# A first norm without the idle product behind each unit's variances

## Chip, cores and metric

The kernel runs on one core of a Trainium2 chip. The metric is the device time of one execution in microseconds (us); of several executions the median is given.

## What is computed

Two layers work on an image batch `x` of 16 x 64 x 36 x 100 (images, channels, rows, columns) in float32. Cut to what matters here, the reference does this:

```python
x = x + _L0_conv_ref(_ln_c(x), L0_conv_w_d, L0_conv_w_u, L0_conv_w_r, L0_conv_w_l)
t = _to_tokens(x)
t = t + _L0_ffn_ref(_ln_t(t), ...)
x = _from_tokens(t, x)
x = x + _L1_conv_ref(_ln_c(x), ...)
t = t + _L1_ffn_ref(_ln_t(_to_tokens(x)), ...)

def _ln_c(v, eps=1e-06):
    m = jnp.mean(v, axis=1, keepdims=True)
    s = jnp.var(v, axis=1, keepdims=True)
    return (v - m) / jnp.sqrt(s + eps)
```

The convolutions are sweeps, in which each image row (then each column) needs the one before it. The first layer's second half routes tokens to experts, the second layer's is a recurrence over 3600 steps. So there are four norms over the 64 channels; the first, `_ln_c(x)` at the very start, is the stage that the change touches.

## The kernel before

The 128 partitions hold two halves of the batch times 64 channels. A norm is cut into 36 units (`UNITS`): four groups of images by nine chunks of four image rows each (`NG`, `NCH`). Each engine runs a list of its own, written out by hand, and the engines meet at semaphores; there is no scheduler. SP loads unit after unit from the input into a ring of three (`sp_norm`, L380) and issues the next load when TensorE has taken the means of a unit out of it.

For the first norm TensorE runs `pe_row_norm` with `i` = 0. Iteration n of its loop does, in this order:

- `spread_out(n - LAG)` (L576, through `spread_one`), with LAG = 12: for a unit of 12 iterations ago, two products that spread the inverse deviations over the channels. At the first unit of a group it waits for the group's reciprocals.
- `take_mean(n)` (L743): four products of 64x64 that subtract the channel mean from unit n. It waits for the load.
- `variances(n - 1)` (L568): four products per unit that average the squares over the channels. They are done for two units at a time, in the odd chunks of a group, and for the ninth chunk by itself.
- in the first norm alone, and from unit 8 on, an idle product behind the variances (`keep_clock`, L863): 512 columns of bfloat16 zeros by 32 columns of zero weights, into PSUM bank 5 (`SPARE`), from which nobody takes its result.

ScalarE squares each centred unit and copies it to the image (L1042, L1043), and takes a square root per group (L1053); VectorE takes a reciprocal per group (L1185) and multiplies the image by the spread values (L1254), from a bank each for the two halves. Ahead of the fourth group's spreads 14 more idle products stand in `spread_out`; the third norm (`pe_row_norm` with `i` = 2) uses the same functions, with mixing products (L710) in each unit and no idle product behind its variances. In the recurrence at the end there are thousands of idle products of 256 columns, from the same function; these stay.

The lines that issue the product behind the variances:

```python
if i == 0 and n >= 8:
    keep_clock(pe, 512, SPARE)
```

`variances` returns early in the even chunks but the last, so that the product is issued in 16 of the iterations.

Of the kernel before, what the change touches and what calls it, by code (L numbers as in the profile page):

```python
# [53 lines left out]
def metaformer(nc, x, conv_w, gate_w, gate_b, weight1, weight2, rnn_w, rnn_v, gamma, beta, out, t_dram, x1_dram, x2_dram):  # L54
# [5 lines left out]
    with ExitStack() as ctx:  # L60
# [226 lines left out]
        VAR, MIX, SPREAD32, SPARE = 3, (4, 5), (6, 7), 5  # L287
# [267 lines left out]
        def variances(pe, i, n, squares):  # L555

            st, g, k = ln[i], n // NCH, n % NCH
            if k % 2 == 0 and k < NCH - 1:
                return
            pe.wait_ge(st.squared, 2 * n + 2)  # L560
            if k == 1 and g:
                pe.wait_ge(st.std, g)
            for m in ((n - 1, n) if k % 2 else (n,)):
                km = m % NCH
                c0 = (190 if i == 3 else 126) - 2 * (km // 2)
                for h in range(2):
                    q = 2 * (km % 2) + h
                    pe.matmul(PS[VAR][32 * q:32 * q + 32, 0:CH], pick[:, c0:c0 + 32], squares[(2 * m + h) % len(squares)],  # L568
                              start=(km < 2), stop=(km >= NCH - 2)).then_inc(st.var, 1)
            if i == 0 and n >= 8:  # L570
                keep_clock(pe, 512, SPARE)

        def spread_one(pe, i, n, h, bank):
            st, g, k = ln[i], n // NCH, n % NCH
# [4 lines left out]
        def pe_token_norm(pe, i):  # L579
# [67 lines left out]
            if i == 1:  # L647
                for g in range(NG):
                    first = g * NCH
                    if g == 0:  # L650
                        move(first)
                    for n in range(first, first + NCH):
                        if n + 1 < first + NCH:
                            move(n + 1)
                        take_mean(n)
                        if n > first:
                            variances(pe, i, n - 1, token_squares)
                    variances(pe, i, first + NCH - 1, token_squares)
                    for n in range(first, first + NCH + 1):
                        if n < first + NCH:  # L660
                            spread_out(n)
                        if n > first:
                            logits(n - 1)
                    pooling(pe, g, lambda: move(first + NCH) if g + 1 < NG else None)
                return
            move(0)
            for n in range(UNITS + LAG):
                if LAG <= n:
                    spread_out(n - LAG)
                if n + 1 < UNITS:  # L670
                    move(n + 1)
                if n < UNITS:
                    centre_and_project(n, 0)
                if 0 < n <= UNITS:
                    variances(pe, i, n - 1, token_squares)
                if n < UNITS:
                    centre_and_project(n, 1)
# [184 lines left out]
        def keep_clock(pe, n, bank=2):  # L862
            pe.matmul(PS[bank][0:32, 0:n], idle[:, 0:32], idle[:, 0:n], start=True, stop=True)  # L863
# [610 lines left out]
```

## Time and profile before

| what | us or share |
|---|---|
| median of 3 runs | 4291.24 |
| lowest and highest of these | 4288.39 and 4291.58 |
| the profiled execution, its time | 4290.47 |
| its span, first to last instruction | 4288.7 |
| TensorE busy, share of the span | 97% |
| ScalarE, VectorE, GpSimd busy | 47%, 31%, 3% |
| mean granted clock of TensorE, share of full speed | 0.985 |

Shares are over the whole span; more than a third of it is the recurrence at the end. The first norm takes up some 125 us at the start, of which the span's first 25 us are setup and the first loads. In the views below PE is TensorE (matmul instructions), ACT ScalarE, DVE VectorE and SP the engine that issues most DMAs. An fp32 product appears as two instructions. The chain of work that ended last gives for each piece its start and its share of the time, which ends where the next piece starts; a row of the timeline gives an instruction's own length, in which the pipeline is included and by which neighbours overlap. The granted clock is a share of TensorE's full 2.4 GHz.

### The profile page before, as it was taken

Reading aid. Unit: us, or ns where it says so; the run is one execution under the profiler, and the core shown is the slowest. Engines: PE = TensorE matmul, PEld = TensorE weight load, DVE = VectorE, ACT = ScalarE, POOL = GpSimd, SP = SyncE. Lnnn points to the kernel's source line nnn. Section 1 sums busy time; section 2 is a strip of 40 time slices with the busy share of each in tenths; the row PEclk is TensorE's granted clock in tenths of the full one; section 3 lists DMA queues with packets and bytes.
Section 4 is the critical chain, followed back from the end, with each engine's and each line's share of the span. In section 5 each row is a group of like instructions: output and inputs, shape, how many; then the busy total and the mean of one; then the engine's idle time right before and its main releaser. Section 6 shows DMA issues by size and latency. Waiting matters only on the chain.

```text
span 4288.7 us, 139744 instructions
## 1 busy us (share of the span) xinstructions
PE 4153.7 (97%) x57258; PEld 3064.1 (71%) x57258; DVE 1330.5 (31%) x2528; ACT 2020.8 (47%) x8972; POOL 119.7 (3%) x243
## 2 busy tenths in 40 slices
PE   8999999998889999999998899999999999999999
PEld 2899999994452799999994366666666666666665
DVE  4555533334555655533335700000000000000000
ACT  5002344445545002344444366666666666666666
POOL 1000000000010000000000000000000000000000
PEclk9999999999999999999999899999999999999999
DMA  5000000003348100000005300000000000000000
GB/s 145 12 0 0 0 0 0 0 0 109 99 115 247 30 0 0 0 0 0 0 0 163 106 15 21 21 15 21 21 15 21 15 21 21 15 21 21 15 21 18
DMA packets 178402, 144.32 MB, mean 34 GB/s; under 512 B 110911, under 2 KB 177503, under 8 KB 178015
## 3 DMA queue, kind: packets, MB, share of 16 engines
q1 hardware_dynamic: 177486, 137.58, 12.3%
q8 instruction: 359, 5.88, 0.6%
q10 hardware_dynamic: 528, 0.63, 0.1%
q14 instruction: 29, 0.23, 0.0%
HBM read 79.19 MB, written 58.98 MB: 32 GB/s over the span
## 4 chain that ended last, share of the span: by engine, by line
PE 93%; DVE 3%; issue 2%; ACT 1%; SPq 0%; DMA 0%; ACTq 0%; POOL 0%; DVEq 0%; POOLq 0%; PEldq 0%
PE ps L944 23%; PE ps L794 21%; PE ps L772 18%; PE ps L863 16%; PE ps L858 3%; PE ps L576 3%; PE ps L568 1%; PE ps L587 1%; PE ps L597 1%; PE ps L743 1%; PE ps L611 1%; DVE rstd L1185 1%; PE ps L835 1%; PE ps L641 1%; PE ps L710 1%
## 5 line engine op out<-in xcount | busy, mean ns | idle before, releaser
L944 PEld LDWEIGHTS ps<-xl,vt 65*32 65x32 f32 x28800 | 1035.0, 108 | 718.8 <-ACT xl L1163 688.0
L1163 ACT ACTIVATE xl<-ps 64x8 f32<-64x8 f32 x7200 | 1180.2, 171 | 653.6 <-PE ps L944 650.0
L944 PE MATMUL ps<-xl,vt 65*32 65x8 f32 x28800 | 1421.4, 183 | 21.2
L863 PE MATMUL ps<-idle 128*32 128x256 bf16 (+1 forms) x5886 | 1373.2, 273 | 3.6 <-POOL ident L489 3.6
L794 PE MATMUL ps<-xl,taps 128*128 128x128 f32 (+2 forms) x7880 | 914.1, 279 | 4.7 <-DVE xl L1357 4.7
L794 PEld LDWEIGHTS ps<-xl,taps 128*128 128x128 f32 x7880 | 913.6, 191 | 5.5 <-issue 5.3
L772 PE MATMUL ps<-split 128*128 128x400 f32 x4140 | 781.1, 351 | 12.5 <-DVE split L1352 12.5
L772 PEld LDWEIGHTS ps<-split 128*128 128x128 f32 x4140 | 779.0, 190 | 16.3 <-issue 14.9
L1443 DVE TENSOR_TENSOR xl<-xl 64x320 f32<-64x320 f32 x180 | 125.2, 696 | 1709.5 <-PEq L948 1700.1
L1017 ACT ACTIVATE img<-xl 128x144 f32 x788 | 368.1, 467 | 546.9 <-DVE xl L1334 546.9
L863 PEld LDWEIGHTS ps<-idle 128*32 128x32 bf16 x5886 | 582.8, 99 | 24.9 <-issue 11.0
L1334 DVE SCALAR_TENSOR_TENSOR xl<-ps,img 128x144 f32<-128x144 f32 x788 | 323.3, 410 | 589.7 <-PE ps L794 589.7
L858 PE MATMUL ps<-xl 128*32 128x40 f32 x5792 | 358.0, 205 | 0.3 <-DVE vt L1435 0.3
L983 ACT ACTIVATE xl<-img 64x400 f32 (+1 forms) x68 | 36.6, 538 | 653.3 <-DVE split L1305 653.3
L1319 DVE SCALAR_TENSOR_TENSOR split<-ps,img 128x400 fp32r<-128x400 f32 x276 | 158.6, 575 | 298.3 <-PE ps L772 298.3
L858 PEld LDWEIGHTS ps<-xl 128*32 128x32 f32 x5792 | 218.6, 111 | 0.5 <-DVE vt L1435 0.5
L1305 DVE TENSOR_TENSOR split<-img,split 128x400 fp32r<-128x400 f32 x280 | 161.2, 576 | 37.5 <-DVE split L1349 0.7
L472 POOL COPY xl<-img 128x160 f32 (+1 forms) x181 | 84.9, 470 | 2890.6 <-PE ps L858 1728.2
L576 PE MATMUL ps<-rstd,spread 32*128 32x400 f32 x576 | 144.5, 580 | 16.8 <-DVE rstd L1185 15.3
L1321 DVE SCALAR_TENSOR_TENSOR img<-ps,img 128x400 f32 x276 | 155.9, 565 | 0.0
L576 PEld LDWEIGHTS ps<-rstd,spread 32*128 32x128 f32 x576 | 53.6, 194 | 106.1 <-issue 34.2
L1066 ACT ACTIVATE taps<-ps 128x400 f32<-128x400 f32 x144 | 72.8, 506 | 114.4 <-PE ps L612 74.5
(154 smaller groups left out, 1672.3 us busy)
## 6 DMA issues: line engine op xcount, KB each, us to landing
ring<-in_x_dram SPq DMA_DIRECT2D x144, 200.0 KB, 3.7
x_dram<-sums SPq DMA_DIRECT2D x144, 200.0 KB, 3.4
t_dram<-sums SPq DMA_DIRECT2D x72, 200.0 KB, 3.6
ring<-t_dram SPq DMA_DIRECT2D x72, 200.0 KB, 3.8
ring<-x_dram SPq DMA_DIRECT2D x72, 200.0 KB, 3.7
xl<-x_dram SPq DMA_DIRECT2D x45, 320.0 KB, 4.7
out_dram<-xl SPq DMA_DIRECT2D x45, 320.0 KB, 3.5
img<-in_L_ffn_weight_dram SPq DMA_DIRECT2D x4, 512.0 KB
```

The source lines that it names most:

```text
L576: pe.matmul(PS[bank][:, 0:CH], spread32[32 * q:32 * q + 32, p * 64:p * 64 + 128], rstd[32 * q:32 * q + 32, (g % 2) * CH:(g % 2 + 1) * CH], ...
L772: ins = pe.matmul(acc[:, :, j0:j1], taps_part[tap_part][:, t0:t0 + 128], line_pairs(h, line_part, j0 + d, j1 + d), start=(tap_part == line ...
L794: last = pe.matmul(acc[:, :, lo:hi], taps[:, (k * NO + d + 2) * 128:(k * NO + d + 3) * 128], column[h][:, :, lo + d:hi + d], start=(n == 0 ...
L858: last = pe.matmul(acc[c * 32:(c + 1) * 32, t0:t0 + FILL_T, :], wsc[1 - h][:, c * 32:(c + 1) * 32], stage[j][:, t0:t0 + FILL_T, :], start= ...
L863: pe.matmul(PS[bank][0:32, 0:n], idle[:, 0:32], idle[:, 0:n], start=True, stop=True)
L944: last = pe.matmul(PS[2 * s + h][c * 32:(c + 1) * 32, t * HB:(t + 1) * HB], vt[:, c * 32:(c + 1) * 32], prev, start=False, stop=True, skip ...
L1017: act.activation(column_at(l, h, x), column[h], ACT.Copy).then_inc(put_back[l][h], 1)
L1163: act.activation(yb[0:64, s % 2, h * HB:(h + 1) * HB, t], PS[s % 2 * 2 + h][0:64, t * HB:(t + 1) * HB], ACT.Sigmoid).then_inc(step_y[h][s ...
L1305: dve.tensor_tensor(line_pairs(h, 1), line, line_pairs(h, 0), ALU.subtract).then_inc(lo[l][h], 1)
L1319: dve.scalar_tensor_tensor(out=line_pairs(h, 0), in0=acc, scalar=0.0, in1=line, op0=ALU.max, op1=ALU.add).then_inc(hi[l][h], 1)
L1321: dve.scalar_tensor_tensor(out=line, in0=acc, scalar=0.0, in1=line, op0=ALU.max, op1=ALU.add).then_inc(state[l][h], 1)
L1334: dve.scalar_tensor_tensor(out=column[h], in0=acc, scalar=0.0, in1=column_at(l, h, x), op0=ALU.max, op1=ALU.add).then_inc(state[l][h], 1)
```

## The change

The call of the idle product in `variances` is taken out. All other idle products, those ahead of the fourth group's spreads among them, stay.

```diff
--- before
+++ after
@@ -567,8 +567,6 @@
                     q = 2 * (km % 2) + h
                     pe.matmul(PS[VAR][32 * q:32 * q + 32, 0:CH], pick[:, c0:c0 + 32], squares[(2 * m + h) % len(squares)],
                               start=(km < 2), stop=(km >= NCH - 2)).then_inc(st.var, 1)
-            if i == 0 and n >= 8:
-                keep_clock(pe, 512, SPARE)
 
         def spread_one(pe, i, n, h, bank):
             st, g, k = ln[i], n // NCH, n % NCH
```

TensorE's list of the program is 16 instructions shorter by it; the other engines' lists hold the same instructions in the same order.

## Rows read from the trace of the kernel before

**Rows 1.** The page: span, and the chain's shares by engine.
```profile
span 4288.7 us, 139744 instructions
...
PE 93%; DVE 3%; issue 2%; ACT 1%; SPq 0%; DMA 0%; ACTq 0%; POOL 0%; DVEq 0%; POOLq 0%; PEldq 0%
```

**Rows 2.** Groups of TensorE instructions, 25 to 107 us: count | busy us, mean ns.
```profile
L863 PE MATMUL ps<-idle 128*32 128x512 bf16 x16 | 6.7, 421 | 0.0
```

**Rows 3.** Busy time by stretch: length, engines' busy us; last PEclk, DMA share, GB/s.
```profile
34.10:40.93 6.83, 6.83 (x33) 1.68 (x33) 2.11 (x4) 3.38 (x8) 0.00 (x0) 0.50 0.29 75
40.93:61.41 20.48, 18.65 (x128) 5.80 (x128) 10.56 (x17) 12.22 (x29) 0.00 (x0) 1.00 0.57 156
61.41:75.06 13.65, 13.65 (x58) 3.30 (x54) 3.67 (x8) 6.64 (x16) 0.00 (x0) 0.50 0.35 92
75.06:109.19 34.13, 31.84 (x202) 10.37 (x202) 17.14 (x29) 19.71 (x47) 0.00 (x0) 1.00 0.41 109
```

**Rows 4.** Chain of waits, a pair at the high level: start us, us, what.
```profile
45.67 0.87 PE ps L576 x4
46.54 0.86 PE ps L743 x8
47.40 1.21 PE ps L576 x3
48.61 0.86 PE ps L743 x8
49.48 0.81 PE ps L568 x8
50.29 0.20 PE ps L863
```

**Rows 5.** Chain of waits, work at the low level.
```profile
40.35 0.41 PE ps L863
...
66.71 0.41 PE ps L863
67.11 1.63 PE ps L576 x4
68.75 1.54 PE ps L743 x8
...
73.46 1.49 PE ps L568 x8
74.95 0.32 PE ps L863
```

**Rows 6.** Chain of waits, first and last idle product of the 13 on it.
```profile
27.09 0.21 PE ps L863
...
105.68 0.21 PE ps L863
```

**Rows 7.** Timeline of TensorE at a group's wait: start, us, what [idle before <-releaser].
```profile
57.98 0.38 PE L863 MATMUL ps<-idle 128*32 128x512 bf16 x1
59.90 0.94 PE L576 MATMUL ps<-rstd,spread 32*128 32x400 f32 x4 [1.55 <-DVE rstd L1185]
```

**Rows 8.** Chain of waits in the third norm, variances and what follows them.
```profile
1342.84 0.81 PE ps L568 x8
1343.64 0.87 PE ps L576 x4
```

**Rows 9.** Waits of SP, 25 to 106 us: total us, times, longest.
```profile
SPq L380 <- PE ps L743: 41.1, 25, 4.7
```

**Rows 10.** Busy time by stretch, the third norm's stretches after its waits.
```profile
1324.34:1331.17 6.83, 6.83 (x36) 1.61 (x36) 3.42 (x7) 2.10 (x6) 0.00 (x0) 0.50 0.87 241
1355.06:1358.47 3.41, 3.41 (x28) 1.16 (x24) 2.41 (x5) 0.00 (x0) 0.00 (x0) 0.50 0.50 123
1385.78:1389.19 3.41, 3.41 (x28) 1.52 (x28) 2.11 (x4) 0.26 (x1) 0.00 (x0) 0.50 0.55 135
```

## The prediction

> **What bounds the kernel now.** I read the page first: TensorE makes up 93% of the chain of work that ended last [rows 1], so a TensorE instruction that leaves the chain shortens the run, unless something else already sets the pace beside it. Next I asked for TensorE's instructions between 25 and 107 us, the part of the first norm where the change lies. There are 16 idle products there [rows 2]. Their mean of 421 ns is not their price: it is the length of one instruction with its pipeline, and neighbours overlap. The price is the distance from the start of one piece of the chain to the start of the next, so the third view is the chain itself, once at the high and once at the low level of TensorE's clock [rows 4, 5]. The fourth view, busy time and granted clock by stretch, says where each level was granted: low (0.50, 1.2 GHz) from 34.10 to 40.93 and from 61.41 to 75.06 us, high (1.00, 2.4 GHz) in the stretches that follow these [rows 3].
>
> The stage is a repeating pair of units: spread, means, spread, means, variances, idle product. At the high level the pair without its product takes 0.87 + 0.86 + 1.21 + 0.86 + 0.81 = 4.61 us and the product 0.20 us more [rows 4]; at the low level, where spread and means again come twice each, it is 2 x 1.63 + 2 x 1.54 + 1.49 = 7.83 us, and the product took 0.41 us where it lay wholly there [rows 5]. TensorE goes from piece to piece with nothing between, so here it is the bound.
>
> **The change, part by part.** It takes out 16 products and nothing else: no wait, no increment, no DMA and no other engine's instruction goes or comes. The products write a PSUM bank that nobody reads, so nobody waits for them. What they cost is their own place in TensorE's order.
>
> Three of the 16 lie after the last means before a wait for the reciprocal. The one at 57.98 us is such a one: after it TensorE still sat idle for 1.55 us, until the reciprocal released the next spread at 59.90 [rows 7]. Taken out, it only makes that idle time longer. I cost these three at nothing; what hides them is the path over ScalarE's square root and VectorE's reciprocal, and if that cover were gone they would cost 0.20 us each, 0.6 us together.
>
> The other 13 stand on the chain, the first at 27.09 us and the last at 105.68 us [rows 6]. Ten of them lie at the high level, at 0.20 to 0.21 us [rows 4, 6]: 2.0 us. Two lie at the low level, at 0.41 us [rows 5]: 0.8 us. One lies across the rise of the clock, at 0.32 us [rows 5]. Sum: 2.0 + 0.8 + 0.3 = 3.1, with the hundredths 3.2 us.
>
> Bounds of this term: nothing, if all were hidden, and 16 x 0.41 = 6.6 us, if all lay on the chain at the low level. I take 3.2, since start-to-start times on the chain are the nearest rows there are.
>
> Is a product really in addition to the variances ahead of it? The third norm has the same code without the idle product. There the variances take 0.81 us and the next spread follows at once [rows 8], and in the first norm they also take 0.81 us and then comes the product with its 0.20 [rows 4]. So it is added in full. The Trainium skill (TensorE: Matmul & The Clock Gate, Part 3: Packing small matmuls) states a rule that speaks against this gain: products that fill different 32-column strips of the array run at the same time. The idle product fills the first strip and the last variance product ahead of it the fourth, so by that rule it would hide beside its neighbour, and the sum would be about zero, 4291.2 us. The rows above speak against it for this order of instructions.
>
> What runs into TensorE once it is quicker? The loads of the ring are issued by SP, and between 25 and 106 us SP waited 25 times for TensorE's means, 41.1 us in all [rows 9]: the input queue follows TensorE, and gets its orders earlier by the same 0.2 us. VectorE's scaling gates the second spread of a pair (1.21 us where the first takes 0.87 [rows 4]), but between that VectorE work and the product lie the means and variances, 1.67 us, so this wait neither grows nor shrinks.
>
> The second term is the clock, and it is the unknown one. One us at the low level costs (7.83 - 4.61) / 7.83 = 0.41 us, so the two low stretches, 6.83 + 13.65 = 20.48 us [rows 3], cost 8.4 us now. The change removes TensorE work of a quarter of the array's columns from just this stage. I take no change for the term. The reason is the third norm: it has no product with its variances (it has mixing products in their stead) and its three low stretches after the same waits last 6.83, 3.41 and 3.41 us [rows 10], no longer than here. The other side: the stretches could go, a gain of up to 8.4 us, or reach on to the next wait for the reciprocal, which is the second rival.
>
> The profiled execution took 4290.47 us with a span of 4288.7 us [rows 1]: 4290.5 - 3.2 = 4287.3 us. The median of the three runs shown is 4291.24, 0.8 us higher; I forecast against the median: 4291.2 - 3.2 = **4288.0 us**, 0.07% less. A measurement of this kernel can tell about 0.2% from no change, 8.6 us, so this forecast is "no change".
>
> **The rivals.**
> First, the products are hidden after all: each spread starts when something else lets it, and the wait moves to where the product was. For it: the second spread of a pair already waits for VectorE. Against it: the spread right behind the product is the other one, with 0.87 us and no wait [rows 4]. Time: 4291.2 us. Chance 0.12.
>
> Second, and on the slower side: without the product the clock comes back later. TensorE falls to the low level after a wait for the reciprocal, and has to work its way up with fp32 products on parts of the array. For it: in the first low stretch a product (at 40.35 us, 0.41 us long) ended just ahead of the rise at 40.93, and the second stretch held two, with the rise during the last of them [rows 3, 5]. Against it: that second rise came with most of the product still ahead, as its 0.32 us show, so means and variances alone stood ahead of it. Price: by the program and the order in the chain, six more units come from 40.93 to the next wait and four from 75.06 on; if the clock stayed low for these, five pairs would take 7.83 - 4.61 = 3.22 us more each: 16.1 us. 4288.0 + 16.1 = 4304.1 us, slower. It decides from 8.6 + 3.2 = 11.8 us on, which is close to four of these five pairs. Chance 0.08. The Trainium skill (TensorE: Matmul & The Clock Gate, Part 1) has the rule behind this: the low level is the default, and only sustained activity of TensorE releases it, so idle work taken out is a risk. This trace agrees that waits are followed by low stretches; by the rule pressed to its end the sum is 4304 us instead of 4288.
>
> Third, the clock falls less often: every later group is shifted by 0.2 us per product, and a fall that now comes after a wait may not come. For it: the wait at the fourth group, within the stretch from 75.06 to 109.19, was passed without a fall [rows 3]. Against it: the third norm fell after all three of its waits [rows 10]. With both stretches gone: 4288.0 - 8.4 = 4279.6 us, faster. Chance 0.08.
>
> **How the numbers follow.** My forecast has 0.72, the hidden product 0.12, the later clock 0.08, the rarer fall 0.08. Forecast and hidden product both lie within 0.2%: 0.84. Faster by over 0.2% is the third rival, 0.08; slower by over 0.2% the second, 0.08. The range goes down to the case in which the longer low stretch alone is absent, 4288.0 - 13.65 x 0.41 = 4282.4 us, and up to half of the second rival's price, 4288.0 + 8.1 = 4296.1 us. Outside are the two clock rivals in full, not quite 2 in 10; the bounds of the products' cost (up to 6.6 us) lie inside.
>
> **What would show it.** Right: between 25 and 107 us the chain has no idle product left, each spread follows the variances' 0.81 us at once, a pair takes 4.6 us at the high level, and the end of the stage comes some 3 us earlier, give or take what the low stretches differ. Hidden: the first spread of a pair has grown from 0.87 to 1.07 us. Later clock: low stretches in the first norm of together more than 40 us. Wrong in another way: a load or VectorE that TensorE now waits for in the stage, or a difference that arises outside of it.

## The result, and the profile after

The changed kernel takes 4297.98 us in the median of 20 runs (4286.14 to 4311.69), the kernel before 4290.67 us in 20 runs (4286.72 to 4296.71). The ratio is 1.0019, 95% interval [1.0013, 1.0026]: 7.3 us slower. The forecast was 4288.0 us and no change that can be told, with a range up to 4296.1 us.

The page of the changed kernel, which answers to [rows 1]: the span is 10.6 us longer, and the chain is made up as before.

```profile
span 4299.3 us, 139712 instructions
...
PE 93%; DVE 3%; issue 2%; ACT 1%; SPq 1%; DMA 0%; ACTq 0%; POOL 0%; DVEq 0%; POOLq 0%; PEldq 0%
```

Busy time by stretch in the first norm of the changed kernel, cut where the granted clock changes. The columns are those of [rows 3], which these rows answer to.

```profile
34.48:48.13 13.65, 13.65 (x62) 3.01 (x56) 3.94 (x8) 6.66 (x16) 0.00 (x0) 0.50 0.36 93
48.13:61.79 13.66, 11.79 (x80) 3.48 (x80) 7.85 (x11) 8.96 (x22) 0.00 (x0) 1.00 0.63 170
61.79:85.68 23.89, 23.77 (x98) 5.69 (x100) 6.38 (x13) 10.09 (x24) 0.00 (x0) 0.50 0.35 92
85.68:95.92 10.24, 8.25 (x56) 2.50 (x60) 5.95 (x8) 5.51 (x14) 0.00 (x0) 1.00 0.61 159
95.92:102.75 6.83, 6.83 (x32) 1.51 (x24) 1.97 (x4) 3.38 (x8) 0.00 (x0) 0.50 0.37 94
116.40:119.81 3.41, 3.41 (x10) 1.20 (x8) 2.90 (x2) 0.00 (x0) 0.00 (x0) 0.50 0.82 210
```

Before, two stretches of 6.83 and 13.65 us followed the waits for the reciprocal, and the third wait passed without a fall [rows 3]. Now there are three, of 13.65, 23.89 and 6.83 us: 44.37 us where there were 20.48. Both kernels have one more, of 3.41 us, beside the 14 idle products ahead of the fourth group; before it is this row:

```profile
109.19:112.61 3.42, 3.42 (x9) 1.17 (x8) 2.81 (x2) 0.00 (x0) 0.00 (x0) 0.50 0.86 206
```

Every trace has a further low stretch that begins among the fourth group's spreads, where the chain goes over VectorE's scaling. From the first of these spreads to the first row product it is 14.3 to 14.7 us in every trace, so this stretch is left out of what follows.

The chain of waits of the changed kernel: first work at the low level (as in [rows 5]), then the place behind the variances at the high level (as in [rows 4]), then the first row product, with which the norm is over.

```profile
66.79 1.54 PE ps L741 x8
68.33 1.49 PE ps L568 x8
69.82 1.63 PE ps L574 x4
...
106.09 0.81 PE ps L568 x8
106.90 0.87 PE ps L574 x4
...
135.22 14.82 PE ps L770 x66
```

The lines moved up by two or three: L741 is the means (L743 before), L574 the spread (L576 before), L770 the row products (L772 before). Each piece takes what it took. The product is gone, the spread follows the variances at once, and it did not grow (0.87 us). Only the number of pieces at the low level differs. In the kernel before, the first row product came at 127.92 us, which the same view shows there:

```profile
127.92 22.16 PE ps L772 x105
```

So the first norm is 7.30 us longer in this pair of traces, as much as the medians differ; that the two agree to the digit is luck, since traces of one kernel differ by some us. The span grew by 3.3 us more, and that comes from the stretch from the second norm's first mean to the second layer's first row product (446.7 us against 443.3), whose code did not change. It took between 440.1 and 449.0 us in the traces of this study, and 435.7 us in the one kernel that edits the third norm, which lies in it; the rest of the run outside of it and of the first norm agrees within 4.3 us in all traces but one, named below.

The 20 timed runs of the changed kernel say the same without a trace. Each comes with its mean granted clock: the fastest, 4286.14 us, had 0.986, the slowest, 4311.69 us, 0.979, and over all 20 pairs I work out a correlation of -0.95 between time and clock.

### The profile page after: what moved, and what is told of

Same layout as the page of the kernel before. It is cut to its first block, busy times and chain, and to the rows that moved or that the text cites. A ratio compares the mean times of both kernels' runs of the same rounds, so it can differ in the third digit from the quotient of the medians.

```text
span 4299.3 us, 139712 instructions
## 1 busy us (share of the span) xinstructions
PE 4163.7 (97%) x57242; PEld 3064.9 (71%) x57242; DVE 1330.8 (31%) x2528; ACT 2016.2 (47%) x8972; POOL 119.6 (3%) x243
## 4 chain that ended last, share of the span: by engine, by line
PE 93%; DVE 3%; issue 2%; ACT 1%; SPq 1%; DMA 0%; ACTq 0%; POOL 0%; DVEq 0%; POOLq 0%; PEldq 0%
PE ps L942 22%; PE ps L792 21%; PE ps L770 18%; PE ps L861 16%; PE ps L856 3%; PE ps L574 3%; PE ps L741 1%; PE ps L568 1%; PE ps L585 1%; PE ps L609 1%; PE ps L595 1%; DVE rstd L1183 1%; PE ps L833 1%; PE ps L708 1%; PE ps L639 1%
## 5 line engine op out<-in xcount | busy, mean ns | idle before, releaser
L770 PE MATMUL ps<-split 128*128 128x400 f32 x4140 | 781.0, 351 | 12.5 <-DVE split L1350 12.5
L770 PEld LDWEIGHTS ps<-split 128*128 128x128 f32 x4140 | 778.9, 190 | 16.3 <-issue 14.9
L574 PE MATMUL ps<-rstd,spread 32*128 32x400 f32 x576 | 149.5, 602 | 17.1 <-DVE rstd L1183 15.8
L574 PEld LDWEIGHTS ps<-rstd,spread 32*128 32x128 f32 x576 | 54.3, 201 | 112.2 <-issue 36.6
```

Of the source, the lines that this page charges most:

```text
L574: pe.matmul(PS[bank][:, 0:CH], spread32[32 * q:32 * q + 32, p * 64:p * 64 + 128], rstd[32 * q:32 * q + 32, (g % 2) * CH:(g % 2 + 1) * CH], ...
L770: ins = pe.matmul(acc[:, :, j0:j1], taps_part[tap_part][:, t0:t0 + 128], line_pairs(h, line_part, j0 + d, j1 + d), start=(tap_part == line ...
```

## The experiments

My theory after the result: the products behind the variances bring TensorE's clock back sooner after a fall. Rivals: they keep it from falling at the waits; or the stage was only shifted in time, and the clock changed at other places in it. All ratios are to runs of the kernel before on the same chip.

**Six products, or the other ten.** Two kernels keep a part of the 16.

```diff
-            if i == 0 and n >= 8:
+            if i == 0 and n >= 8 and k in (3, 5):
```

> Six of the 16 idle products stay: those of the third and fifth chunk index of the later groups, the first two behind each wait for the reciprocal. If the products work by bringing the clock back sooner after a fall, these six do the whole work: about 4290 us, and low stretches in the first norm of together about 20 us, as before. If the products work by keeping the clock from falling at the waits, these six do nothing: about 4298 us, low stretches of together about 40 us, as in the changed kernel. If it is only the shift of the stage against the clock's rhythm, something in between, 4293 to 4295 us.

```diff
-            if i == 0 and n >= 8:
+            if i == 0 and n >= 8 and k in (1, 7, 8):
```

> The other ten products stay: those of the last two variance steps of a group and the one just ahead of the wait for the reciprocal. If the products bring the clock back sooner after a fall, these do little: about 4297 us. If they keep it from falling, about 4290 us with fewer or shorter low stretches.

Measured: with the six 4293.13 us, ratio 1.0007 [0.9995, 1.0019]; with the ten 4293.54 us, 1.0011 [1.0002, 1.0020]. Both intervals overlap that of the changed kernel (1.0019 [1.0013, 1.0026]), and the first contains 1.0000 too: the times don't show how much of the work either set does. The traces, one of each kernel, do differ. The low stretches with the six, then with the ten:

```profile
35.30:48.96 13.66, 13.66 (x56) 3.46 (x58) 3.25 (x7) 6.70 (x16) 0.00 (x0) 0.50 0.35 96
62.61:79.68 17.07, 16.95 (x68) 4.38 (x70) 4.28 (x9) 6.77 (x16) 0.00 (x0) 0.50 0.33 89
93.33:110.40 17.07, 17.07 (x68) 4.42 (x70) 4.21 (x8) 6.76 (x16) 0.00 (x0) 0.50 0.29 77
```

```profile
34.66:48.31 13.65, 13.65 (x62) 3.03 (x56) 3.94 (x8) 6.67 (x16) 0.00 (x0) 0.50 0.34 93
```

With the six, right behind the waits, the clock fell after all three waits, 47.80 us in all, as in the changed kernel. With the ten it fell after the first wait alone. Both are what I had expected for products that keep the clock from falling, and not for my theory. But it is one trace of each, and a low stretch can last into the second half of a group, where the ten lie, so my split by place was no clean split by cause.

**Idle products in the wait.** Nothing behind the variances, but seven idle products ahead of the wait for the reciprocal in groups one to three.

```diff
+                    if i == 0 and n < LAST:
+                        for _ in range(7):
+                            keep_clock(pe, 512, SPARE)
                     pe.wait_ge(st.inverse, g + 1)
```

> No product behind the variances, but seven idle products ahead of the wait for the reciprocal in groups one to three, where TensorE sat idle for 1.6 to 1.8 us (seven take 1.5 us at the high level). If falls at these waits are the root of the low time, and idle time there the root of the falls, the clock stays up more often: 4286 us, at best 4280 us with no low stretch in the first norm. If the falls come from idle time ahead of this place or from what the stage itself does, about 4298 us, or 4300 us where the seven run at the low level (3.0 us) and end after the reciprocal.

Measured: 4278.94 us, ratio 0.9978 [0.9968, 0.9989], faster than both kernels. The timeline of TensorE at the third wait, and the stretches of the first norm, in this kernel (L864 is the idle product, L574 the spread):

```profile
77.09 1.67 PE L864 MATMUL ps<-idle 128*32 128x512 bf16 x7
79.02 0.94 PE L574 MATMUL ps<-rstd,spread 32*128 32x400 f32 x4 [0.25 <-DVE rstd L1186]
```

```profile
25.00:52.00 27.00, 25.27 (x175) 7.74 (x171) 11.99 (x22) 19.34 (x47) 0.00 (x0) 1.00 0.65 176
52.00:79.00 27.00, 25.96 (x175) 8.25 (x174) 15.68 (x22) 18.36 (x44) 0.00 (x0) 1.00 0.61 165
79.00:100.00 21.00, 20.73 (x124) 7.16 (x125) 11.31 (x19) 10.75 (x25) 0.00 (x0) 1.00 0.30 77
100.00:105.00 5.00, 4.90 (x29) 2.49 (x27) 3.97 (x8) 0.00 (x0) 0.00 (x0) 1.00 0.83 191
```

In the changed kernel the same wait has 1.72 us of idle time:

```profile
94.81 0.94 PE L574 MATMUL ps<-rstd,spread 32*128 32x400 f32 x4 [1.72 <-DVE rstd L1183]
```

Filled, 0.25 us is left, the spread starts when the reciprocal lets it, as ever, and no low stretch follows any of the three waits. The first row product comes at 115.13 us:

```profile
115.13 34.99 PE ps L773 x176
```

So the falls at the waits hang on the idle time there: filled, the stage needs no product behind the variances. The seven cost nothing, since they lie in a wait.

**Both together.** The seven and the six, as an edit of the kernel with the seven alone:

```diff
+            if i == 0 and n >= 8 and k in (3, 5):
+                keep_clock(pe, 512, SPARE)
```

> The seven products ahead of each wait, and the six behind it. If both the falls and the slow return are real and apart, this is the fastest of the four, 4283 us or less; if only the return counts, about 4290 us, as with the six alone; if only the falls, the same as with the seven alone, plus 1.2 us for the six products.

Measured: 4283.11 us, 0.9982 [0.9973, 0.9991]. It is not faster than with the seven alone; the two intervals overlap, so the 1.2 us that the six should cost can't be told from nothing. In its trace no low stretch follows the three waits, which leaves the six nothing to bring back. The same with all 16:

```diff
+            if i == 0 and n >= 8:
+                keep_clock(pe, 512, SPARE)
```

> The seven products ahead of each wait, and all 16 behind the variances. If the seven keep the clock up, the 16 have nothing left to bring back, and their direct price shows: 12 or 13 on the chain at 0.20 us, 2.5 us more than the kernel with the seven alone (278.9 us above 4000 there), so about 4281.5 us. If the price of the product was mis-sized too, the difference is nothing (4279 us) or well over 4 us.

Measured: 4284.62 us, 0.9988 [0.9979, 0.9996]. The two ratios, 0.9988 here and 0.9978 with the seven alone, differ by 4 us with overlapping intervals, and cannot give the price. The traces can, since neither has a low stretch in the first norm. The first row product with seven and 16:

```profile
117.82 32.34 PE ps L775 x159
```

117.82 - 115.13 = 2.69 us, against 13 x 0.20 to 0.21 = 2.7 us by the chain [rows 4, 6]. A second trace without products and without low time, that of the kernel with the third norm's waits filled too (below), has its first row product at 115.68 us; by it the price is 2.1 us. So the direct price at the high level is 2.1 to 2.7 us, close to what I took.

**Three products in the wait** instead of seven.

```diff
-                        for _ in range(7):
+                        for _ in range(3):
```

> Three products ahead of each wait (0.6 us at the high level) where seven stood, none behind the variances. If what idle time is left decides whether the clock falls, some falls come back: between 4282 and 4294 us, with low stretches in the first norm in the trace. If any work there is enough, 4279 us as with seven.

Measured: 4295.82 us, 1.0016 [1.0004, 1.0028], a little over what was expected for it. The timeline of TensorE at one wait:

```profile
54.71 0.81 PE L864 MATMUL ps<-idle 128*32 128x512 bf16 x3
56.64 0.94 PE L574 MATMUL ps<-rstd,spread 32*128 32x400 f32 x4 [1.12 <-DVE rstd L1186]
57.51 0.93 PE L744 MATMUL ps<-ring,centre 64*64 64x400 f32 x8
58.37 1.70 PE L574 MATMUL ps<-rstd,spread 32*128 32x400 f32 x4
```

1.12 us idle is left, and two pieces later the same spread takes 1.70 us: the clock has fallen, for 20.48 us; behind the other two waits of this trace it did not. It is not enough to put something into the wait. This trace also has some 9 us more in the second layer's column sweep than the others (465.5 us, 456.7 before), for which I have no cause; it is the exception named above.

**The third norm too.** Seven ahead of each wait of the first and of the third norm. In the third they write a bank of the spread values, so TensorE first waits until these are used.

```diff
+                    if n < LAST:
+                        if i == 2 and n:
+                            pe.wait_ge(st.normed, 2 * n)
+                        for _ in range(7):
+                            keep_clock(pe, 512, SPARE if i == 0 else SPREAD32[0])
                     pe.wait_ge(st.inverse, g + 1)
```

> Seven products ahead of each wait of the first norm and of the third, none behind the variances. The third norm has low stretches of about 14 us together in the traces so far, worth 0.41 us each: if they hang on its waits as those of the first norm do, 4 to 5 us less than with the first norm alone, 4274 us. If the third norm falls for other reasons, 4279 us.

Measured: 4274.88 us, 0.9966 [0.9955, 0.9977], the lowest median of the study, though its interval overlaps that of the first norm's seven alone (0.9978 [0.9968, 0.9989]). Its third norm in the view by stretch keeps the high level past all three waits:

```profile
1280.00:1300.00 20.00, 19.11 (x168) 5.30 (x164) 7.46 (x15) 12.94 (x32) 0.00 (x0) 1.00 0.97 293
1300.00:1390.00 90.00, 87.79 (x680) 25.90 (x677) 62.13 (x110) 48.92 (x113) 0.00 (x0) 1.00 0.85 248
```

**The two kernels once more**, for a second trace each, without an edit.

> The changed kernel once more, for a second trace. If the slower time comes from the low stretches of the first norm, their sum times 0.41 us accounts for the end of the norm in this execution too: the first row product at 115 us plus 0.41 us per low us ahead of it. If it comes from elsewhere, the two do not go together.

> The kernel before once more, for a second trace. If the end of the first norm follows the low time, the first row product of the rows comes at 117.8 us plus 0.42 us per us of low time ahead of it; 117.8 is where it came with all 16 products and no low stretch.

Measured: the changed kernel 4301.17 us, the kernel before 4288.50 us, one run each. The low stretches, first in the changed kernel, then in the kernel before:

```profile
56.56:80.45 23.89, 23.89 (x98) 5.81 (x100) 6.31 (x12) 10.15 (x24) 0.00 (x0) 0.50 0.35 90
...
90.69:104.34 13.65, 13.65 (x62) 2.96 (x54) 4.00 (x8) 6.60 (x16) 0.00 (x0) 0.50 0.34 92
```

```profile
35.87:49.52 13.65, 13.65 (x56) 3.43 (x57) 3.23 (x6) 6.58 (x16) 0.00 (x0) 0.50 0.38 100
```

And their first row products, again the changed kernel first:

```profile
131.12 19.02 PE ps L770 x91
```

```profile
124.47 25.60 PE ps L772 x127
```

Eleven traces now say how low time and the end of the first norm go together:

| trace | products behind the variances | low us ahead of it | first row product, us |
|---|---|---|---|
| seven in the wait, none else | 0 | 0 | 115.13 |
| seven in the wait, third norm too | 0 | 0 | 115.68 |
| three in the wait | 0 | 23.89 | 126.01 |
| changed kernel, second trace | 0 | 37.54 | 131.12 |
| changed kernel | 0 | 47.78 | 135.22 |
| seven in the wait, and six | 6 | 3.41 | 118.16 |
| the six | 6 | 47.80 | 136.95 |
| the ten | 10 | 13.65 | 122.52 |
| seven in the wait, and 16 | 16 | 0 | 117.82 |
| before, second trace | 16 | 13.65 | 124.47 |
| before | 16 | 23.89 | 127.92 |

Without products (131.12 - 115.13) / 37.54 = 0.43 and (135.22 - 115.13) / 47.78 = 0.42 us per us of low time; with them (127.92 - 117.82) / 23.89 = 0.42, and 0.49 in the short one. The six and the ten give 0.43 and 0.44, their own 0.2 us each on the chain taken off, and the three in the wait 0.46. My price was 0.41. In the four traces with seven in the wait none of 12 waits was followed by a low stretch; in the six traces with nothing in the wait, 12 of 18 were. In the second trace of the changed kernel a part of its excess lies behind the first norm, as in the first.

**Falls made sure.** These two are to tell return from fall. VectorE does two more reciprocals, into a part of a buffer that is not in use then, ahead of the reciprocal of groups one to three. TensorE waits so long that the clock falls at each wait; only what follows can differ.

```diff
             dve.wait_ge(ln[i].std, g + 1)
+            if i == 0 and g < NG - 1:
+                for j in range(2):
+                    dve.reciprocal(sums[:, 2 * UNIT + j * CH:2 * UNIT + (j + 1) * CH], r0)
             dve.reciprocal(r0, r0).then_inc(ln[i].inverse, 1)
```

With the 16 products:

> The kernel before, with two more reciprocals (2.66 us each) ahead of the reciprocal of groups one to three, so that TensorE waits some 7 us there and the clock surely falls at each of the three waits. Only what comes after a fall can then differ between this kernel and the next one. The waits alone add 16 us; with three falls some 4300 to 4310 us.

Without them:

> The same two reciprocals in the changed kernel. If the products bring the clock back sooner after a fall, this is slower than the kernel with the products: longer low stretches in each of three groups, 7 us or more in the median. If they only keep falls away, it is 3 us quicker than the kernel with them, their direct price, since all three falls are there in both.

Measured: with the products 4309.29 us (4307.37 to 4316.28, 5 runs), without 4316.39 us (4310.35 to 4322.01, 5 runs), 7.1 us apart; the ratios to the kernel before are 1.0052 [1.0038, 1.0065] and 1.0062 [1.0049, 1.0076]. The low stretches with the products:

```profile
35.92:46.16 10.24, 7.37 (x32) 1.99 (x33) 4.83 (x6) 2.61 (x7) 0.00 (x0) 0.50 0.16 42
66.64:87.12 20.48, 16.36 (x66) 3.92 (x66) 8.27 (x10) 6.74 (x16) 0.00 (x0) 0.50 0.24 63
104.19:114.43 10.24, 7.89 (x33) 1.96 (x33) 4.40 (x5) 3.13 (x8) 0.00 (x0) 0.50 0.16 41
```

and without:

```profile
36.19:46.43 10.24, 7.62 (x32) 1.84 (x32) 4.58 (x5) 2.86 (x8) 0.00 (x0) 0.50 0.16 42
66.91:94.22 27.31, 24.12 (x98) 5.94 (x100) 9.44 (x14) 10.15 (x24) 0.00 (x0) 0.50 0.30 79
104.46:124.94 20.48, 16.75 (x68) 4.12 (x68) 7.89 (x10) 6.77 (x16) 0.00 (x0) 0.50 0.24 61
```

Three falls each, as meant; 40.96 us of low time with the products, 58.03 without. If the products only kept falls away, the kernel without them would have been 3 us quicker. It was slower, in the medians and in the traces: the first row product comes at 151.61 us without them and 147.09 with them, 4.5 us apart, which is 17.07 x 0.42 less 2.7. The ranges and intervals of the two overlap, so the size of 7 us is not sharp, but in 22 of the 25 pairs of a run with and a run without them the one with them is quicker. So keeping falls away is not all that the products do.

That they do the rest by bringing the clock back is not shown. With the products the clock rose at 46.16 us in the first group, ahead of the first product behind the wait, and at 114.43 us in the third, 0.2 us after that product's start:

```profile
46.32 0.38 PE L863 MATMUL ps<-idle 128*32 128x512 bf16 x1
...
114.22 0.49 PE L863 MATMUL ps<-idle 128*32 128x512 bf16 x1
```

So 10.24 of the 17.07 us were saved in the third group, where nearly nothing of a product stood behind the wait, and 6.83 us in the second, where two did. A stage that lies elsewhere in time when the clock changes would look like this too.

## Why the prediction was wrong

- **The products' own price was right.** I took 3.2 us, with three of the 13 at the low level or on its edge; with all at the high level it measured 2.1 to 2.7 us, where the chain gives 2.7. That the product is added in full behind the variances was right too. The Trainium skill (TensorE: Matmul & The Clock Gate, Part 3: Packing small matmuls) let one expect that it hides beside its neighbour in another column strip; the 2.1 to 2.7 us say that it does not here.
- **No new wait came**: the spread behind the variances kept its 0.87 us, and the pace of a pair is the old one without the product.
- **The price of the low level was right**: 0.41 us per us by the pairs, 0.42 to 0.49 in the traces with 13 us of low time or more.
- **The step that failed is "I take no change for the term"**, the term being the clock. In its place 44.37 us of low time stood in the first trace and 37.54 us in the second, against 20.48 and 13.65 us before, all ahead of the fourth group's 14 products. From trace to trace of the first pair: 23.89 us more, times 0.42, is 10.0 us, less 2.7 us for the products is 7.3 us, which is the difference of the first row products. I had named this as the second rival, with a chance of 0.08 and its mark of "together more than 40 us", which the first trace meets and the second just misses. It came at 10.0 of its full price of 16.1 us: 4288.0 + 10.0 = 4298.0, and 4297.98 was measured. My range ended at half of that price, 4296.1 us, and so fell short.
- **Why I took it so.** I leaned on the third norm, in which three stretches of 6.83, 3.41 and 3.41 us follow the waits without such products [rows 10]. That stage is another one: its mixing products stand in every unit between spread and means. And I read one execution: the first norm of the same kernel before has 20.48 us of low time in one trace and 13.65 in the next. Against the rival I held that one rise came with most of a product still ahead [rows 5]. It shows only that a rise can come without it, not how long it takes. And what I called the wait at the fourth group, passed without a fall, is the third wait, whose spread starts at 89.51 us; the fourth group has the low stretch at 109.19 us, just behind my rows.
- The Trainium skill (TensorE: Matmul & The Clock Gate, Part 1) has the low level as the default, and activity as what releases it. That rule spoke against the change, and the runs agree with it: work that nobody reads was worth more than it cost, 4297.98 against 4290.67 us.
- What stays open: by what way the products shorten the low time. With all 16 the clock fell after three of six waits in two traces, without them after five of six; with the ten after one of three, with the six after three of three. That points at products ahead of a wait keeping the clock up, but is too few to tell; and with the falls made sure, the kernel with the products was still the quicker one. That the stage was shifted in time was not tried by itself. And only the first norm is accounted for; the traces also differ by some us from the second norm to the second row sweep, whose code is the same in both.

## What to carry to other kernels

An idle product has two prices: its own time, which the chain gives well, and what it does for TensorE's clock, which only runs without it show. Where a stage lies right behind waits of TensorE, count the low stretches in more than one trace before taking their sum as fixed. The better place for idle products is inside the wait itself, where they cost nothing and leave no fall to recover from: seven in each of three waits gave 4278.9 us against 4289.3 for the kernel before on the same chip, and 4274.9 against 4289.4 with the third norm's waits filled as well, but three in each did not help.

## What the runs showed that was not expected

- With TensorE busy all the time, the first norm still stayed at the low level for up to 23.89 us (13.65 to 23.89 us in four of the five stretches of the two traces of the changed kernel); I had taken the stretches of the kernel before, at most 13.65 us, as what this work makes of a fall.
- Whether the 14 idle products ahead of the fourth group are on the chain depends on the clock beside them. In the first traces of both kernels they ran at the low level and took 4.81 us of it. Where the clock was up there, as with seven in the wait, and also in the second trace of either kernel, the reciprocal took their place. The chain of the changed kernel, then of the kernel with seven in the wait:

```profile
116.13 4.81 PE ps L861 x14
```

```profile
98.08 2.66 DVE rstd L1186
100.73 0.04 issue
100.78 0.99 PE ps L574 x8
```
